# Cross-attention of a two-layer Perceiver block: another load order, a halved first normalisation, no flip matrix, and 8 of 13 row-sum columns formed on VectorE

## Chip, cores, metric

One Trainium2 chip, one core. The metric is the device time of one execution in microseconds (us), the median of the runs shown. Lower is better. TensorE is PE, VectorE is DVE, ScalarE is ACT, GpSimd is POOL, and SyncE is SP, which here only issues loads.

## What is computed

Two layers, each a cross-attention, a self-attention and a feed-forward part, each with a layer norm in front and a residual. The change touches the first cross-attention and one quantity that is formed beside it for the second.

```python
x = x + _L0_xattn_ref(_layernorm(x), ctx, ctx, ...)     # x: 16 x 64 x 512, ctx: 16 x 1601 x 512
...
x = x + _L1_xattn_ref(_layernorm(x), ctx, decay, W_in, b_in, W_out, b_out, gamma, beta)

def _L0_xattn_ref(x1, x2, x1_2, ...):
    energy = jnp.einsum('bcn,bmn->bcm', x1, x2)
    attn = jax.nn.softmax(energy, axis=-1)
    attn = attn / (RENORM_EPS + attn.sum(axis=1, keepdims=True))
    x_r = jnp.einsum('bcm,bmn->bcn', attn, x1_2)
    t = x1 - (jnp.einsum('oc,bcn->bon', conv_w, x_r) + conv_b[None, :, None])
    # batch norm over (batch, n), relu, + x1

def _L1_xattn_ref(Z, kv, decay, ...):
    K = sigmoid(decay)                       # s = K * s + x_t over the 1601 rows, all states averaged
    summary = mean over t of (states @ W_out.T + b_out)
```

The recurrence of the second cross-attention is linear and only the mean of its states is used. So the kernel needs, for each batch, one weighted sum of the 1601 context rows (512 numbers). The weight of a row is the sum of the powers of K that are left for it. This sum is called the row sum here. The same weights serve all batches.

## The kernel before

Everything is float32. The first cross-attention is the function `phase_a`. It works on 8 pairs of batches, since two batches of 64 queries fill 128 partitions. The context is read from memory twice: as transposed columns (`ctT`, three tiles of 512 context rows for both batches of the pair, 2 MB each, and `ctL`, the last 65 rows) for the energies, and as rows (`ctx`, 3 MB and 130 KB a batch, in three buffers) for the attention product and the row sum.

The order of the work is written out by hand. For the pair p, PE runs

- `columns(p, c)`, L596: the exponentials of the pair times the small matrix `cws` (convolution and normalisers), 13 blocks of 128 context rows in five groups of 3, 3, 3, 3 and 1. Each group goes into one of two PSUM banks. DVE takes it out (L450 to L453, `take_a2`), and PE may write a bank again once that is done.
- between these groups `energy(p + 1, c)`, L580: the energies of the next pair, chunk by chunk. A chunk needs its column tile.
- `weighted_sum(2p)`, L610: the row sum of a batch, 13 products of a 32-column stationary matrix `wz` with 128 context rows each, spread over four column groups of PE (block i goes to group i modulo 4).
- `attend(p)`, L623: 26 products with the context rows of both batches.
- `weighted_sum(2p + 1)`.

On DVE a pair is `take_a2(p)`, `soft_max(p + 1)` (the row maximum L434, and after ACT's exponential the matrix `cws`), and `take_out(p)` (the result of `attend`, with its statistics).

All large loads stand in one queue, SP's, which runs through them in order and waits where a buffer is not free: for the pair p the four column tiles, each once the energies of the pair p - 1 have read it, then the rows of the batches 2p and 2p + 1, each once `weighted_sum` and `attend` have read what is in its buffer:

```python
for b in (2 * p, 2 * p + 1):
    if b >= CS:                                   # CS = 3 buffers
        sp.wait_ge(s_ws, b - CS + 1)
        sp.wait_ge(s_out, (b - CS) // 2 + 1)      # L374: attend of an earlier pair has ended
```

Ahead of the first pair, x is loaded in two halves and normalised as a whole (statistics L399 to L404, square root on ACT, L408), transposed on PE (L557) and copied out by ACT (L513). The weights of the row sum come from a scan on DVE (L415, along one partition row of 1601 weights, which lies in `E`). PE turns them into columns (L564), and a product with a matrix `flip` reverses their order (L568).

After the last pair DVE combines the statistics, PE averages them (L639), ACT takes a square root and then writes the normalised result (L545).

Of the kernel before, what the change touches and what calls it, by code (L numbers as in the profile page):

```python
# [11 lines left out]
P = 128  # L12
# [51 lines left out]
def bc(ap, *shape):  # L64

    return ap.to_broadcast(list(shape))
# [186 lines left out]
def constants(nc, g):  # L253
# [3 lines left out]
    with nc.Block() as block:  # L257
        @block.gpsimd
        def _(pool):
            pool.memset(g.ident[:], 0.0).then_inc(used, 1)  # L260
            pool.memset(g.identb[:], 0.0).then_inc(used, 1)
            pool.memset(g.flip[:], 0.0).then_inc(used, 1)
# [4 lines left out]
            pool.wait_ge(used, 7)  # L267
            for m in (g.ident, g.identb):
# [3 lines left out]
            pool.affine_select(out=g.flip[:], in_=g.flip[:], compare_op=ALU.not_equal, fill=1.0, base=-(P - 1),  # L272
                               pattern=[[1, P]], channel_multiplier=1).then_inc(made, 1)

            for n, off in enumerate((-T, 0, T)):
                pool.affine_select(out=g.halves[:], in_=g.halves[:], compare_op=ALU.not_equal, fill=0.5, base=off,
                                   pattern=[[-1, P]], channel_multiplier=1).then_inc(made, 1)
                pool.wait_ge(made, 4 + n)
# [7 lines left out]
            pool.wait_ge(made, 9)  # L286
            pool.affine_select(out=g.quads[:], in_=g.quads[:], compare_op=ALU.is_ge, fill=0.0, base=3,
                               pattern=[[4, B]], channel_multiplier=-1).then_inc(made, 1)
            pool.wait_ge(made, 10)
# [3 lines left out]
def phase_a(nc, g, w):  # L293
# [10 lines left out]
    E = sb("E", [P, M + T - 1])  # L304
# [19 lines left out]
    wrev = colr[:, :, 0]  # L324
# [10 lines left out]
    s_xt, s_wz, s_wr, s_wp, s_wc = (sem(n) for n in ("xt", "wz_zero", "wrow", "wcol_psum", "wrev"))  # L335
    s_wf, s_w, s_wt = sem("wflip_psum"), sem("wcol"), sem("wtot")
# [16 lines left out]
    with nc.Block() as block:  # L353
        @block.sync
        def _(sp):
            xv = w["x"].rearrange("(a b) t n -> (b t) a n", b=2)
            for q in range(2):
                half = slice(q * NP // 2, (q + 1) * NP // 2)
                sp.dma_start(g.X[:, half, :], xv[:, half, :]).then_inc(s_x[q], 16)
            for p in range(NP):  # L360
                for c in range(4):
                    if p >= 1 and c < 3:
                        sp.wait_ge(s_ec, 4 * (p - 1) + c + 1)
                    if p >= 2 and c == 3:
                        sp.wait_ge(s_ec, 4 * (p - 1))
                    if c < 3:
                        sp.dma_start(ctT[:, c].rearrange("p h k n -> p (h k n)"), w["ctxT"][p, c]).then_inc(s_T[c], 16)
                    else:
                        sp.dma_start(ctL[:, p % 2].rearrange("p h k n -> p (h k n)"), w["ctxL"][p])\
                            .then_inc(s_T[3 + p % 2], 16)  # L370
                for b in (2 * p, 2 * p + 1):
                    if b >= CS:
                        sp.wait_ge(s_ws, b - CS + 1)
                        sp.wait_ge(s_out, (b - CS) // 2 + 1)  # L374
                    main = w["ctx"][b, 0:MF * P, :].rearrange("(p i) n -> p i n", i=MF)
                    sp.dma_start(ctx[:, b % CS, 0:MF, :], main).then_inc(s_C[b % CS], 16)
                    sp.dma_start(ctx[0:ML, b % CS, MF, :], w["ctx"][b, MF * P:M, :]).then_inc(s_C[b % CS], 16)

        @block.gpsimd
        def _(pool):  # L380
            pool.memset(cw[:], 0.0).then_inc(s_pch, 1)
            pool.memset(wrow[:, 0:T - 1], 0.0).then_inc(s_wz, 1)
            pool.memset(wz[:], 0.0).then_inc(s_wz, 1)

            for p in range(NP):
                pool.wait_ge(s_xn, p + 1)
                pool.tensor_tensor(g.X[:, p, :], g.X[:, p, :], xt[:, p, :], ALU.add).then_inc(s_xt, 1)
# [6 lines left out]
        def _(dve):  # L394
            ch = Chain(dve, s_dch)
            for p in range(NP):
                if p % (NP // 2) == 0:
                    dve.wait_ge(s_x[p // (NP // 2)], 16)
                nc.vector.bn_stats(st[:, p, :], g.X[:, p, :]).then_inc(s_stat, 1)  # L399
            dve.wait_ge(s_stat, NP)  # L400
            for p in range(NP):
                nc.vector.bn_aggr(mv[:, p, :], st[:, p, :]).then_inc(s_stat, 1)
            dve.wait_ge(s_stat, 2 * NP)
            nc.vector.tensor_scalar(sd[:], mv[:, :, 1], LN_EPS, None, ALU.add).then_inc(s_stat, 1)  # L404
            dve.wait_ge(s_sd, 1)
            ch.link(nc.vector.reciprocal(rstd[:], sd[:]))
            for p in range(NP):
                nc.vector.tensor_scalar(xt[:, p, :], g.X[:, p, :], mv[:, p, 0:1], rstd[:, p:p + 1],  # L408
                                        ALU.subtract, ALU.mult).then_inc(s_xn, 1)
# [4 lines left out]
            dve.wait_ge(s_wz, 1)  # L414
            nc.vector.tensor_tensor_scan(wrow[:, T - 1:], bc(kk[:, 0:1], P, M), bc(g.ones[:, 0:1], P, M), 0.0,  # L415
                                         ALU.mult, ALU.add).then_inc(s_wr, 1)
            dve.wait_ge(s_wr, 1)
            nc.vector.tensor_reduce(g.wtot[:], wrow[:, T - 1:], AX.X, ALU.add).then_inc(s_wt, 1)
            dve.wait_ge(s_wp, 1)
            nc.vector.tensor_copy(wrev, wsb[:, 0:MT]).then_inc(s_wc, 1)  # L420
            dve.wait_ge(s_wf, 1)
            dve.wait_ge(s_wz, 2)
            nc.vector.tensor_copy(wz[:, :, 0], wsb[:, 16:16 + MT]).then_inc(s_w, 1)

            def soft_max(p):
                if p == 0:
                    dve.wait_ge(s_xt, NP)
# [30 lines left out]
            def take_out(p):  # L458
                dve.wait_ge(s_out, p + 1)
# [5 lines left out]
            dve.wait_ge(s_xnt, NP)  # L465
            soft_max(0)
            for p in range(NP):
# [31 lines left out]
        def _(act):  # L499
# [7 lines left out]
            act.wait_ge(s_stat, 2 * NP + 1)  # L507
            nc.scalar.activation(sd[:], sd[:], ACT.Sqrt).then_inc(s_sd, 1)
# [7 lines left out]
            def exponential(p):  # L516
# [3 lines left out]
                else:  # L520
                    act.wait_ge(s_wt, 1)
                    act.wait_ge(s_wp, 1)
# [11 lines left out]

            exponential(0)
# [15 lines left out]
        def _(pe):  # L551
            for p in range(NP):
# [6 lines left out]
            pe.wait_ge(s_xnc, NP)  # L559

            pe.wait_ge(s_wr, 1)
            for i in range(MT):
                first, step = (T - 1 + M - 1 - i - MF * (P - 1), MF) if i < MF else (0, 1)
                last = nc.tensor.matmul(wsb[:, i:i + 1], wrow[0:1, first:first + step * (P - 1) + 1:step],  # L564
                                        g.ones[0:1, 0:1], start=True, stop=True)
            last.then_inc(s_wp, 1)
            pe.wait_ge(s_wc, 1)
            nc.tensor.matmul(wsb[:, 16:16 + MT], g.flip[:], wrev, start=True, stop=True).then_inc(s_wf, 1)  # L568

            def energy(p, c):  # L570
# [4 lines left out]
                if c == 0 and p >= 1:  # L575
                    pe.wait_ge(s_exp, p)
# [23 lines left out]
            def weighted_sum(b):  # L600
# [6 lines left out]
                for i in range(MT):  # L607
# [3 lines left out]
                                            start=(i < 4), stop=(i + 4 >= MT))  # L611
# [14 lines left out]

            for c in range(4):
                energy(0, c)
            for p in range(NP):
# [5 lines left out]
                weighted_sum(2 * p)  # L635
                attend(p)
                weighted_sum(2 * p + 1)
# [283 lines left out]
def phase_c(nc, g, w, tern):  # L921
# [49 lines left out]
    with nc.Block() as block:  # L971
# [32 lines left out]
        def _(dve):  # L1004
# [75 lines left out]
            V.tensor_copy(wsT[:].rearrange("p k n -> p (k n)"), yo[1][:, 0:KC * B]).then_inc(s_wsc, 1)  # L1080
# [732 lines left out]
def layout(a, np):  # L1813
# [12 lines left out]
    c = a["ctx_2048"]  # L1826
# [20 lines left out]
def build(nc, w, out):  # L1847
    with ExitStack() as mem:
# [5 lines left out]
        g.quads = sb("quads", [4 * B, B])  # L1854
# [36 lines left out]
```

## Time and profile before

| | us |
|---|---|
| median of 3 runs (lowest, highest) | 1358.02 (1356.89, 1360.35) |
| the profiled execution | 1355.99 |
| its span, first to last instruction | 1354.3 |
| `phase_a` within it: up to L639 on PE | 401.44 |
| busy: PE, DVE, ACT, POOL | 1134.4, 607.2, 394.3, 66.6 |

All spans and starts below are counted from the first instruction of the profiled execution. Its time is 1.7 us longer than its span. Busy times are sums over the whole program, so what a stage waits for has to be read from that stage's own rows.

### The profile page before, as it was taken

Reading aid. Unit: us, or ns where it says so; the run is one execution under the profiler, and the core shown is the slowest. Engines: PE = TensorE matmul, PEld = TensorE weight load, DVE = VectorE, ACT = ScalarE, POOL = GpSimd, SP = SyncE. Lnnn points to the kernel's source line nnn. Section 1 sums busy time; section 2 is a strip of 40 time slices with the busy share of each in tenths; the row PEclk is TensorE's granted clock in tenths of the full one; section 3 lists DMA queues with packets and bytes.
Section 4 is the critical chain, followed back from the end, with each engine's and each line's share of the span. In section 5 each row is a group of like instructions: output and inputs, shape, how many; then the busy total and the mean of one; then the engine's idle time right before and its main releaser. Section 6 shows DMA issues by size and latency. Waiting matters only on the chain. (4 is left out here: it accounts for less than half of the span.)

```text
span 1354.3 us, 14595 instructions
## 1 busy us (share of the span) xinstructions
PE 1134.4 (84%) x5667; PEld 691.6 (51%) x5682; DVE 607.2 (45%) x1267; ACT 394.3 (29%) x629; POOL 66.6 (5%) x83
## 2 busy tenths in 40 slices
PE   2888669668885999999967764789977999999997
PEld 1422223222233766666643332565544788888886
DVE  5221112112125345344356897498973544444443
ACT  2000000000013656544337772133332222222221
POOL 4000000000001000000000026100000000000000
PEclk9798889779897899999988997679987999999999
DMA  7946955875626013000010000400001111111001
GB/s 307 381 164 280 378 221 223 344 288 213 277 99 249 0 63 125 1 1 0 1 57 0 1 1 0 172 1 1 1 1 47 47 47 47 47 47 48 0 0 63
DMA packets 18116, 143.62 MB, mean 106 GB/s; under 512 B 3216, under 2 KB 3216, under 8 KB 11264
## 3 DMA queue, kind: packets, MB, share of 16 engines
q1 hardware_dynamic: 17136, 142.52, 26.5%
q8 instruction: 46, 0.75, 0.2%
q10 hardware_dynamic: 912, 0.17, 0.1%
q14 instruction: 22, 0.18, 0.0%
HBM read 140.45 MB, written 2.10 MB: 105 GB/s over the span
## 5 line engine op out<-in xcount | busy, mean ns | idle before, releaser
L580 PE MATMUL a_en<-a_ctT,a_xnT 128*64 128x512 f32 x384 | 102.7, 686 | 69.6 <-DMA a_ctT<-in_ctxT 69.6
L1705 DVE TENSOR_TENSOR f_hl<-f_hp,f_hh 128x512 fp32r<-128x512 f32 x36 | 24.9, 692 | 163.2 <-ACT f_hh L1743 163.2
L580 PEld LDWEIGHTS a_en<-a_ctT,a_xnT 128*64 128x64 f32 x384 | 29.2, 158 | 126.9 <-DMA a_ctT<-in_ctxT 71.0
L623 PE MATMUL a_out<-a_ctx,a_a 128*64 128x512 f32 (+1 forms) x416 | 91.1, 594 | 0.0
L1734 ACT ACTIVATE f_sa<-f_a 128x512 f32<-128x512 f32 x36 | 21.5, 598 | 233.3 <-PE f_a L1756 233.3
L450 DVE TENSOR_SCALAR a_colr<-a_ring 128x6 f32<-128x6 f32 (+1 forms) x40 | 6.4, 160 | 173.0 <-PE a_ring L596 172.9
L523 ACT ACTIVATE a_E<-a_en,a_nmax 128x1601 f32<-128x1601 f32 x8 | 12.8, 1596 | 225.8 <-DVE a_nmax L434 225.8
L773 DVE TENSOR_REDUCE b_nmax<-b_sc 128x1 f32<-128x512 f32 x64 | 44.2, 691 | 70.0 <-PE b_sc L882 70.0
L900 PEld LDWEIGHTS b_av<-b_vT,b_wT 128*128 128x128 f32 x512 | 62.7, 193 | 22.6 <-ACT b_wT L826 19.3
L900 PE MATMUL b_av<-b_vT,b_wT 128*128 128x64 f32 x512 | 71.2, 283 | 0.0
L819 ACT ACTIVATE b_wts<-b_sc,b_nmax 128x512 f32<-128x512 f32 x64 | 44.0, 687 | 63.6 <-DVE b_nmax L773 63.6
L1756 PE MATMUL f_y<-exp_wh,f_hh 128*128 128x512 f32 x144 | 58.2, 404 | 3.6 <-DVE X L1693 3.0
L623 PEld LDWEIGHTS a_out<-a_ctx,a_a 128*64 128x64 f32 (+1 forms) x416 | 29.2, 137 | 61.5 <-issue 61.5
L1756 PE MATMUL f_a<-f_xnT,exp_wh 128*128 128x512 f32 x144 | 56.8, 395 | 1.6 <-ACT f_xnT L126 1.6
L610 PE MATMUL a_wsb<-a_ctx,a_wz 128*32 128x512 f32 (+1 forms) x416 | 58.0, 596 | 0.0
L1756 PE MATMUL f_y<-exp_wh,f_hl 128*128 128x512 f32 x144 | 56.5, 393 | 0.0
L1756 PE MATMUL f_y<-exp_wl,f_hh 128*128 128x512 f32 x144 | 56.5, 393 | 0.0
L1756 PE MATMUL f_a<-f_xnT,exp_wl 128*128 128x512 f32 x144 | 56.5, 392 | 0.0
L1756 PE MATMUL f_a<-f_xnL,exp_wh 128*128 128x512 f32 x144 | 56.5, 392 | 0.0
L1756 PE MATMUL f_b<-f_xnT,exp_wh 128*128 128x512 f32 x144 | 56.0, 389 | 0.0
L1756 PE MATMUL f_b<-f_xnL,exp_wh 128*128 128x512 f32 x144 | 56.0, 389 | 0.0
L1756 PE MATMUL f_b<-f_xnT,exp_wl 128*128 128x512 f32 x144 | 56.0, 389 | 0.0
(316 smaller groups left out, 2127.3 us busy)
## 6 DMA issues: line engine op xcount, KB each, us to landing
a_ctT<-in_ctxT SPq DMA_DIRECT2D x24, 2048.0 KB, 19.8
a_ctx<-in_ctx SPq DMA_DIRECT2D x16, 3072.0 KB
exp_raw<-in_m SPq DMA_DIRECT2D x27, 512.0 KB, 4.5
b_tern_raw<-in_f SPq DMA_DIRECT2D x4, 2048.0 KB, 7.2
a_ctL<-in_ctxL SPq DMA_DIRECT2D x8, 260.0 KB, 24.5
a_ctx<-in_ctx SPq DMA_DIRECT2D x16, 130.0 KB
X<-in_x SPq DMA_DIRECT2D x2, 1024.0 KB, 8.8
e_wqkv<-in_wqkv SPq DMA_DIRECT2D x1, 1536.0 KB, 6.5
```

Of the source, the lines that this page charges most:

```text
L450: ch.link(nc.vector.tensor_scalar(r, v[:, :, 128:130], 1e-9, None, ALU.add))
L523: nc.scalar.activation(E[:, 0:M], en[:, 0:M], ACT.Exp, bias=nmax[:, 0:1], accum_out=rsum[:, 0:1])\
L580: last = nc.tensor.matmul(en[h * T:(h + 1) * T, 512 * c:512 * c + chunk_cols(c)], xnT[:, k, b * T:(b + 1) * T], moving(p, h, c, k), start= ...
L610: last = nc.tensor.matmul(wsb[32 * q:32 * q + 32, :], wz[0:rows, i, :], ctx[0:rows, b % CS, i, :], start=(i < 4), stop=(i + 4 >= MT))
L623: last = nc.tensor.matmul(out[h * T:(h + 1) * T, :], a2[0:rows, i, h * T:(h + 1) * T], ctx[0:rows, (2 * p + h) % CS, i, :], start=(i == 0) ...
L773: nc.vector.tensor_reduce(nmax[:, u % 4:u % 4 + 1], sc[u % 2][:], AX.X, ALU.max, negate=True)\
L819: nc.scalar.activation(wts[:, u % 2, :], sc[u % 2][:], ACT.Exp, bias=nmax[:, u % 4:u % 4 + 1], accum_out=rsum[:, u % 4:u % 4 + 1]).then_in ...
L900: last = nc.tensor.matmul(av[u % 2][:, 0:T], wT[:, u % 3, f, :], vT[:, p % 2, f, h * T:(h + 1) * T], start=(f == 0), stop=(f == KC - 1))
L1705: V.tensor_tensor(hl[:, j % 2, c, :], hp[:, u % 2, :], hh[:, j % 2, c, :].bitcast(F32), ALU.subtract)\
L1734: A.activation(sa[:, u % 2, :], pa[u % 2][:], ACT.Silu).then_inc(s_sa, 1)
L1756: last = nc.tensor.matmul(out, a, b, start=(n == 1), stop=(n == 3 * len(parts)))
```

## The change

Five edits, all in `phase_a` and where its results are read:

- The host lays the context out with its rows reversed, so the weights are used in the order in which the scan makes them. The matrix `flip` is gone. The weights reach the 128 partitions through memory: ACT stores the row of 1601 weights, waits, and loads it as columns (`wc`), and DVE copies these into `wz` after the first softmax.
- x is normalised in two halves, the second half of x is loaded behind the first column tile, and PE puts the transposes between the first energies.
- SP's queue has another order. The column tiles of a pair stand ahead of rows that are needed later.
- The row sum is split. DVE forms the blocks 0 to 7 (the column tiles 0 and 1) from the transposed context: an elementwise product of a 128x512 tile with the weights, whose sum along the row goes to `wacc`. There are 16 of these for a pair, one after the other, 8 ahead of the third group of `take_a2` and 8 ahead of the fourth. PE keeps the blocks 8 to 12. A column tile 0 or 1 may now be loaded again only when these sums have read it too. The second cross-attention adds both parts (one more small addition).
- The last pair's second `weighted_sum` stands ahead of `attend`. POOL adds the normalised x into X only when all of it is there.

```diff
@@ SP
+            def load_columns(p, c):
+                if p >= 1 and c < 3:
+                    sp.wait_ge(s_ec, 4 * (p - 1) + c + 1)
+                if p >= 1 and c < 2:
+                    sp.wait_ge(s_wv, 16 * (p - 1) + 8 * (c + 1))
...
+            load_x(0)
+            load_columns(0, 0)
+            load_x(1)
+            for c in range(1, 4):
+                load_columns(0, c)
+            load_rows(0)
+            for c in range(4):
+                load_columns(1, c)
+            load_rows(1)
+            load_rows(2)
             for p in range(NP):
                 for c in range(4):
...
-                for b in (2 * p, 2 * p + 1):
-                    if b >= CS:
-                        sp.wait_ge(s_ws, b - CS + 1)
-                        sp.wait_ge(s_out, (b - CS) // 2 + 1)
...
+                    if p + 2 < NP:
+                        load_columns(p + 2, c)
+                for b in (2 * p + 3, 2 * p + 4):
+                    if b < 2 * NP:
+                        load_rows(b)
@@ DVE
+            def weighted_columns(p, c):
...
+                dve.wait_ge(s_T[c], 16 * (p + 1))
+                for h in range(2):
+                    for k in range(KC):
+                        b = 2 * p + h
+                        n = 16 * p + 8 * c + 4 * h + k
+                        if n >= 1:
+                            dve.wait_ge(s_wv, n)
+                        nc.vector.scalar_tensor_tensor(junk[:], ctT[:, c, h, k, :], 1.0, wb[:, c, :], ALU.mult, ALU.mult,
+                                                       accum_out=g.wacc[:, k, b, c:c + 1]).then_inc(s_wv, 1)
...
                 for c in range(5):
+                    if c in (2, 3) and p + 1 < NP:
+                        weighted_columns(p + 1, c - 2)
...
             dve.wait_ge(s_xnt, NP)
+            for c in range(2):
+                weighted_columns(0, c)
             soft_max(0)
+            spread_weights()
@@ ACT
+            act.wait_ge(s_wr, 1)
+            act.dma_start(wline.rearrange("(o m) -> o m", o=1), wrow[0:1, :]).then_inc(s_wl, 16)
+            act.wait_ge(s_wl, 16)
+            act.dma_start(wc[:, 0:MF], wline[0:MF * P].rearrange("(p i) -> p i", i=MF)).then_inc(s_wc, 16)
@@ PE
-                for i in range(MT):
+                for i in range(8, MT):
...
+            transpose_x(0)
             for c in range(4):
                 energy(0, c)
+                for p in range(2 * c + 1, min(2 * c + 3, NP)):
+                    transpose_x(p)
...
                 weighted_sum(2 * p)
+                if p == NP - 1:
+                    weighted_sum(2 * p + 1)
                 attend(p)
-                weighted_sum(2 * p + 1)
+                if p < NP - 1:
+                    weighted_sum(2 * p + 1)
```

SP's queue at its start, before (X is x, a_ctT a column tile, a_ctL the last 65 columns, a_ctx the rows of one batch in two transfers):

```order
L359 DMA X<-in_x 128x4x512 x2
L367 DMA a_ctT<-in_ctxT 128x4096 x3
L369 DMA a_ctL<-in_ctxL 128x520
L376 DMA a_ctx<-in_ctx 128x6144
L377 DMA a_ctx<-in_ctx 65x512
L376 DMA a_ctx<-in_ctx 128x6144
L377 DMA a_ctx<-in_ctx 65x512
L367 DMA a_ctT<-in_ctxT 128x4096 x3
```

The same place in the changed kernel:

```order
L358 DMA X<-in_x 128x4x512
L368 DMA a_ctT<-in_ctxT 128x4096
L358 DMA X<-in_x 128x4x512
L368 DMA a_ctT<-in_ctxT 128x4096 x2
L370 DMA a_ctL<-in_ctxL 128x520
L378 DMA a_ctx<-in_ctx 128x6144
L379 DMA a_ctx<-in_ctx 65x512
L368 DMA a_ctT<-in_ctxT 128x4096 x3
L370 DMA a_ctL<-in_ctxL 128x520
L378 DMA a_ctx<-in_ctx 128x6144
L379 DMA a_ctx<-in_ctx 65x512
L378 DMA a_ctx<-in_ctx 128x6144
```

The second pair's column tiles moved ahead of the rows of the second batch, and the same shift by one holds for all later pairs.

DVE in a pair from the second group of `take_a2` on, in the changed kernel (a_wb holds the weights, wacc the sums). Before, the two rows of L461 are not there:

```order
L500 TENSOR_TENSOR a_a2<-a_ring1,a_colr 128x3x64 x2
L461 SCALAR_TENSOR_TENSOR a_junk,wacc<-a_ctT,a_wb 128x512 x8
L497 TENSOR_SCALAR a_colr<-a_ring0 128x6
L498 RECIPROCAL a_colr<-a_colr 128x6
L500 TENSOR_TENSOR a_a2<-a_ring0,a_colr 128x3x64 x2
L461 SCALAR_TENSOR_TENSOR a_junk,wacc<-a_ctT,a_wb 128x512 x8
L497 TENSOR_SCALAR a_colr<-a_ring1 128x6
L498 RECIPROCAL a_colr<-a_colr 128x6
L500 TENSOR_TENSOR a_a2<-a_ring1,a_colr 128x3x64 x2
L497 TENSOR_SCALAR a_colr<-a_ring0 65x2
```

So the last two full groups and the short one, which `attend` waits for, stand behind 16 new instructions.

## Rows read from the trace of the kernel before

**Rows 1.** PE in order of time: start, us, line, what, in brackets its wait.

```profile
25.76 0.66 PE L557 MATMUL a_ring<-ident,a_xt 128*128 128x128 f32 x4 [0.49 <-DVE a_xt L408]
...
42.37 12.02 PE L580 MATMUL a_en<-a_ctT,a_xnT 128*64 128x512 f32 x48
...
59.10 2.97 PE L596 MATMUL a_ring<-a_cws,a_E 128*128 128x130 f32 x12 [4.25 <-DVE a_cws L439]
...
94.11 1.61 PE L596 MATMUL a_ring<-a_cws,a_E 128*128 128x130 f32 x12
106.79 5.36 PE L580 MATMUL a_en<-a_ctT,a_xnT 128*64 128x512 f32 x16 [11.08 <-DMA a_ctT<-in_ctxT]
...
122.41 3.62 PE L610 MATMUL a_wsb<-a_ctx,a_wz 128*32 128x512 f32 x26
125.96 11.38 PE L623 MATMUL a_out<-a_ctx,a_a 128*64 128x512 f32 x52
...
378.43 1.61 PE L596 MATMUL a_ring<-a_cws,a_E 128*128 128x130 f32 x12
...
401.44 0.38 PE L639 MATMUL a_out<-a_bn,halves 128*128 128x2 f32 x2
```

**Rows 2.** The waits of SP's queue: total us, times, longest.

```profile
SPq L374 <- PE a_out L623: 292.7, 7, 43.9
```

**Rows 3.** SP's queue in order of time.

```profile
91.55 1.66 SPq L367 DMA_DIRECT2D a_ctT<-in_ctxT  x3
...
375.04 0.34 SPq L376 DMA_DIRECT2D a_ctx<-in_ctx  x1
```

**Rows 4.** Stretches: us, busy by engine (PE, PEld, DVE, ACT, POOL), clock, DMA share, GB/s.

```profile
140.00:160.00 20.00, 9.01 (x40) 3.75 (x34) 1.86 (x8) 0.60 (x1) 0.00 (x0) 0.74 1.00 418
188.00:198.00 10.00, 1.19 (x11) 1.00 (x9) 1.86 (x8) 0.29 (x1) 0.00 (x0) 0.71 0.99 393
340.00:360.00 20.00, 16.05 (x78) 5.99 (x78) 2.39 (x11) 0.00 (x0) 0.00 (x0) 0.77 1.01 428
```

**Rows 5.** The same view where the last rows land.

```profile
384.00:385.00 1.00, 1.00 (x16) 0.29 (x12) 0.19 (x2) 0.00 (x0) 0.00 (x0) 1.00 0.45 154
```

**Rows 6.** DVE in order of time, ahead of the first pair.

```profile
13.60 2.47 DVE L399 BATCH_NORM_STATS2 st<-X 128x6 f32<-128x512 f32 x4 [13.60 <-DMA X<-in_x]
16.59 2.47 DVE L399 BATCH_NORM_STATS2 st<-X 128x6 f32<-128x512 f32 x4 [0.51 <-DMA X<-in_x]
...
54.97 1.83 DVE L434 TENSOR_REDUCE a_nmax<-a_en 128x1 f32<-128x1601 f32 x1 [12.17 <-PE a_en L580]
```

**Rows 7.** DVE in order of time, in the feed-forward part.

```profile
734.36 0.75 DVE L1013 SCALAR_TENSOR_TENSOR c_xr<-c_xn,c_c,c_g 128x512 f32<-128x512 f32 x1
...
737.77 2.28 DVE L1031 CUSTOM_DVE_ANT_0 c_hh<-c_hh,c_g 128x2048 f32<-128x2048 f32 x1
739.98 0.08 DVE L1031 DVE_READ_ACCUMULATOR2_ANT c_c<- 128x1 f32 x1
740.10 0.16 DVE L1034 RECIPROCAL c_c<-c_c 128x1 f32<-128x1 f32 x1
```

**Rows 8.** DVE in order of time: two groups of `take_a2`.

```profile
95.15 0.17 DVE L450 TENSOR_SCALAR a_colr<-a_ring 128x6 f32<-128x6 f32 x1 [3.00 <-PE a_ring L596]
...
96.53 0.62 DVE L453 TENSOR_TENSOR a_a<-a_ring,a_colr 128x192 f32<-128x192 f32 x2
```

**Rows 9.** ACT and DVE in order of time, at both ends of `phase_a`.

```profile
20.20 1.28 ACT L510 ACT_TABLE_LOAD   x1
...
398.00 0.75 DVE L460 SCALAR_TENSOR_TENSOR a_xt<-a_xt,a_vec,a_out 128x512 f32<-128x512 f32 x1 [13.81 <-PE a_out L623]
...
400.11 0.16 DVE L476 TENSOR_TENSOR a_bn<-a_bn 128x1 f32<-128x1 f32 x1
...
402.71 1.28 ACT L542 ACT_TABLE_LOAD   x1 [0.56 <-ACT a_wrow_out L530]
...
405.02 5.75 ACT L545 ACTIVATE a_ctT<-a_xt,a_bn 128x512 f32<-128x512 f32 x8 [0.81 <-DVE a_bn L486]
```

More of the change, by code:

```diff
@@ L355, in _, with load_x @@
         def _(sp):
-            xv = w["x"].rearrange("(a b) t n -> (b t) a n", b=2)
-            for q in range(2):
+            def load_x(q):
+                xv = w["x"].rearrange("(a b) t n -> (b t) a n", b=2)
                 half = slice(q * NP // 2, (q + 1) * NP // 2)
                 sp.dma_start(g.X[:, half, :], xv[:, half, :]).then_inc(s_x[q], 16)
+            def load_columns(p, c):
[3 more added lines that the diff above has]
+                    sp.wait_ge(s_wv, 16 * (p - 1) + 8 * (c + 1))
+                if p >= 2 and c == 3:
+                    sp.wait_ge(s_ec, 4 * (p - 1))
+                if c < 3:
+                    sp.dma_start(ctT[:, c].rearrange("p h k n -> p (h k n)"), w["ctxT"][p, c]).then_inc(s_T[c], 16)
+                else:
+                    sp.dma_start(ctL[:, p % 2].rearrange("p h k n -> p (h k n)"), w["ctxL"][p])\
+                        .then_inc(s_T[3 + p % 2], 16)
@@ L395, in _, with statistics, normalise @@
             ch = Chain(dve, s_dch)
[L396 to L409, printed above, removed]
+            H = NP // 2
+            def statistics(q):
+                dve.wait_ge(s_x[q], 16)
+                for p in range(q * H, (q + 1) * H):
+                    nc.vector.bn_stats(st[:, p, :], g.X[:, p, :]).then_inc(s_stat, 1)
+                dve.wait_ge(s_stat, (2 * H + 1) * q + H)
+                for p in range(q * H, (q + 1) * H):
+                    nc.vector.bn_aggr(mv[:, p, :], st[:, p, :]).then_inc(s_stat, 1)
+                dve.wait_ge(s_stat, (2 * H + 1) * q + 2 * H)
+                half = slice(q * H, (q + 1) * H)
+                nc.vector.tensor_scalar(sd[:, half], mv[:, half, 1], LN_EPS, None, ALU.add).then_inc(s_stat, 1)
+            def normalise(q):
+                half = slice(q * H, (q + 1) * H)
+                dve.wait_ge(s_sd, q + 1)
+                ch.link(nc.vector.reciprocal(rstd[:, half], sd[:, half]))
+                for p in range(q * H, (q + 1) * H):
+                    nc.vector.tensor_scalar(xt[:, p, :], g.X[:, p, :], mv[:, p, 0:1], rstd[:, p:p + 1],
+                                            ALU.subtract, ALU.mult).then_inc(s_xn, 1)
+            statistics(0)
+            normalise(0)
+            statistics(1)
+            normalise(1)
             dve.wait_ge(s_k, 1)
@@ L458, in take_out @@
             def take_out(p):
+                dve.wait_ge(s_xt, p + 1)
                 dve.wait_ge(s_out, p + 1)
@@ L465, in _ @@
             dve.wait_ge(s_xnt, NP)
+            for c in range(2):
+                weighted_columns(0, c)
             soft_max(0)
+            spread_weights()
             for p in range(NP):
@@ L506, in _ @@
                     act.dma_start(vec[h * T:(h + 1) * T, n:n + 1], src.rearrange("(c o) -> c o", o=1)).then_inc(s_cw, 16)
-            act.wait_ge(s_stat, 2 * NP + 1)
-            nc.scalar.activation(sd[:], sd[:], ACT.Sqrt).then_inc(s_sd, 1)
+            for q in range(2):
+                act.wait_ge(s_stat, (q + 1) * (NP + 1))
+                half = slice(q * NP // 2, (q + 1) * NP // 2)
+                nc.scalar.activation(sd[:, half], sd[:, half], ACT.Sqrt).then_inc(s_sd, 1)
             act.wait_ge(s_d, 16)
@@ L551, in _, with transpose_x @@
         def _(pe):
-            for p in range(NP):
+            def transpose_x(p):
                 pe.wait_ge(s_xn, p + 1)
```

95 lines of the change are left out of this document (45 added, 50 removed).

## The prediction, made before the changed kernel was run

> **What bounds the kernel now.** I read first the page's busy times, then the PE instructions of `phase_a` in order of time, then the waits and issues of SP's queue, then stretches of the DMA engines, and last the rows of DVE that resemble the new instruction. The page's chain of waits starts from the last instruction and does not reach `phase_a`, so the bound has to be read from its own rows.
>
> In [rows 1] a pair begins where `columns` starts: 59.10, 94.11, and so on to 378.43 for the last. The first pair takes 35.0 us without a wait of PE. The six after it take (378.43 - 94.11) / 6 = 47.4 us each. The difference stands in front of the first energy chunk: 11.08 us for a column tile, and then a chunk of 5.36 us, where three chunks together took 12.02 us ahead of the first pair. So PE is idle about 11 us a pair and slow for a moment after it.
>
> Why is the tile late? SP's queue waits 292.7 us in seven pieces at L374, for `attend` [rows 2]. Behind that wait stand the next column tiles, though the energies that free them ended long before: in the second pair they are issued at 91.55 [rows 3], with 3.3 MB of rows in front of them, and PE wants them at 95.7. While they come, the DMA engines are busy throughout, at 393 to 428 GB/s [rows 4]. After that they stand still. A pair needs 2 x (3072 + 130) + 3 x 2048 + 260 KB = 13.1 MB, which at 418 GB/s is 31.4 us of the 47.4. Neither PE (35.0) nor the DMA (31.4) is full; the order of the queue makes them take turns.
>
> **The change part by part: a pair.** Three chains now run beside each other, and the longest sets the time of a pair.
>
> - *DMA.* The column tiles of the pair after next are issued as soon as the energies (and for two tiles DVE) have read them, and the rows behind `attend` have a whole pair to arrive. At 418 GB/s: 31.4 us. Ends of the range: 393 GB/s gives 33.4, 428 gives 30.7 [rows 4].
> - *PE.* 13 blocks of the row sum take 3.62 us [rows 1]. They go over four column groups, at most 4 in one; 5 blocks have at most 2 in one, so half the time is my value, 1.8, and 5/13 of it, 1.4, the lower end. Two a pair: 35.0 - 3.6 = 31.4 us.
> - *DVE.* `attend` waits for the whole of `take_a2`, which now holds the 16 new instructions. From the start of `columns` to the first group 95.15 - 94.11 = 1.0 us, two groups take 97.15 - 95.15 = 2.0 [rows 8], two more 2.0, and the short one 0.7 (an estimate from its width). That is 5.7 us + 16 d, where d is the time of one new instruction. Then `attend` 11.4 and the second row sum 1.8 [rows 1]. The pair takes 18.9 + 16 d.
>
> *What d is.* The trace before has no such instruction. The nearest two read two float32 tiles from SBUF: L1013, the same operation over 512 elements without a sum, 0.75 us, and L1031, a product with a sum along the row over 2048, which takes 740.10 - 737.77 = 2.33 us with its 0.08 us accumulator read [rows 7]. Between them lie 1.53 us for 1536 elements, 1.0 ns an element, so L1031 with its sum costs hardly more than L1013 would at that length. The lower end is a quarter of L1031, 0.58; the upper end is L1013 with an accumulator read and the 0.05 us handover that follows L1031 on top, 0.88. I take 0.75, L1013's own time, which has the same operation and width. The DVE chain is then 18.9 + 12.0 = 30.9 us. With a smaller d it would no longer be the longest, so the lower end changes nothing in a pair.
>
> The Trainium skill, in Vector Engine (DVE) Microarchitecture Reference, section Points that are easy to get wrong, says that a scalar_tensor_tensor with two sources in SBUF that are not bf16 runs at half its rate, as no port is left to read the accumulator. L1031 also reads two float32 sources with an accumulator and is not halved; whether the built-in operation is, no row here shows.
>
> So the three chains are 31.4, 31.4 and 30.9 us. As they wait for each other at several places, I take 31.6. That is seven pairs (59.10 to 378.43, 319.3 us before) in 221.2: **-98.1 us**.
>
> **The start.** The second half of x, which landed at 16.59 [rows 6], now has a 2.1 MB tile in front: 5.0 us later, 21.6. Before, 20.20 + 1.28 + 0.20 - 16.59 = 5.1 us went from there to the end of ACT's exponential of the decay [rows 9]; half the aggregations save 0.3, so it ends at 26.4. ACT's copies of the transposed x stand behind it in ACT's order, and so the halved normalisation gains nothing there. First copy done at 27.2. PE has been idle and runs the first chunk at about 5.4 us [rows 1]; then come seven transposes at 0.66, two chunks at 4.0, the tail at 0.7, and a tenth for each handover: 46.7. There DVE, which waits for the last transpose, starts its first 16 sums: 12.0 us, to 58.7. The scan, the copies of the weights and their way through memory (started by ACT behind its last copy) lie under these 12 us; the POOL additions lie ahead. Without that cover the way through memory would cost its two transfers in a row. From the maximum to `columns` it takes 59.10 - 54.97 = 4.1 us [rows 1, 6], so `columns` starts at 62.8 instead of 59.10: **+3.7 us**. The removed products with the weights and `flip` (which stood ahead of the first energies at 42.37) are paid back by this wait. Meanwhile SP's queue stands, as the next pair's first tile waits for DVE's first 8 sums; that tile is issued at 52.7 and lands at about 60, ahead of its use at 64.7.
>
> **The last pair.** Its rows are issued at the end of the `attend` before it. Alone they take from 375.04 to about 384.5 [rows 3, 5], 9.5 us. The pair starts 1.8 us behind that `attend`, so the last rows are there 7.8 us after its start; the second row sum 1.8, `attend` 11.4, DVE's statistics 2.4 (398.00 to 400.27) [rows 9]: 23.4 us to L639 against 401.44 - 378.43 = 23.0: **+0.4 us**. ACT has now copied the last row sum before `attend`, so its 1.28 us table load at 402.71 can run ahead of the wait for the square root, as the table load for the first square root did: from L639 to L545 3.6 us become 2.3, **-1.3 us**. The additional sum in the second cross-attention (0.2 us) and the removed set-up of `flip` cancel.
>
> Sum: -98.1 + 3.7 + 0.4 - 1.3 = -95.3. The profiled execution of 1355.99 becomes 1260.7, and as it lies 2.0 below the median of the runs, I predict **1263 us**.
>
> **The rivals.**
>
> - *DVE longer, d = 0.88.* For it: the accumulator read may not overlap. Pair 33.0 us, +1.4 x 7 and 2.1 at the start: 1275. At d = 1.0 it is 1290.
> - *The DMA engines keep only 393 GB/s* when loads, PE and DVE all touch SBUF without a pause. Pair 33.4 us: +12.6, 1276.
> - *Half rate of the new instruction.* d = 0.75 + 0.51 = 1.26. Against it L1031. Pair 39.1 us: +7.5 x 7 + 8.2, 1324. This is the rule of Vector Engine (DVE) Microarchitecture Reference in the Trainium skill.
> - *The loads stay late.* Tiles 0 and 1 are now also held by DVE, and everything behind them in SP's queue with them. If PE kept its 11 us of waiting, only the shorter row sums would be left, about 3.6 x 8 = 29 us: 1329. Against it: DVE has read tile 1 about 16 us into a pair (1.0 + 2.0 + 6.0 + 1.0 + 6.0), the energies that need it again come 38 us in (a pair and 6.5), and two tiles transfer in 10.
> - *Slower than before.* The sums stand in series on DVE and in front of `attend`, 16 x 8 = 128 of them in all. The gain of 95 us is used up at d = 0.75 + 95 / 128 = 1.5 us. At 1.6 the kernel takes 1371. Against it: twice the nearest row.
>
> **How the numbers follow.** Forecast 0.55, longer DVE 0.20, slower DMA 0.10, half rate 0.07, late loads 0.04, slower 0.03, something else 0.01. The range reaches from 1250 (428 GB/s and so 0.7 less a pair, the chains of PE and DVE as much shorter with five blocks at 1.4 us and a smaller d, the start 3 us earlier with d = 0.58) to 1290 (d = 1.0) and holds the first three. Measurement tells 0.3% (4 us) from no change; all cases but the last two are faster by more than that: faster 0.96, same 0.01, slower 0.03.
>
> **What the changed profile would show.** Right: pairs of 31 to 32 us on PE, no DMA wait of more than 1 us at the energies, DMA above 0.9 busy from 60 to 270 us, L461 at 0.7 to 0.8 us from start to start, `columns` of the first pair near 63 and L639 near 307. Wrong: L461 above 0.9, a wait of PE at `attend` for `take_a2` of several us, the wait at L374's successor still followed by a wait of the energies, or a first pair that starts later than 66.

## The result, and the profile after

The changed kernel takes **1272.1 us**, the median of 4 runs (1268.23 to 1277.76), where the kernel before takes 1358.72 on the same chip (4 runs, 1356.89 to 1360.35). The ratio is 0.9366, with a 95% interval of 0.9328 to 0.9404. So the kernel became 6.3% faster, and the time is 9 us above the forecast of 1263 and inside its range. The profiled execution is the longest of the four, 1277.76 us with a span of 1276.0.

The page of the changed kernel, its busy times and the GB/s of its 40 slices (31.9 us each):

```profile
PE 1101.7 (86%) x5383; PEld 681.8 (53%) x5398; DVE 692.2 (54%) x1528; ACT 393.5 (31%) x630; POOL 65.6 (5%) x80
...
DMA  7599999972600120000100004000010111111001
GB/s 302 231 418 409 408 404 400 401 291 104 262 3 23 54 123 1 1 1 2 60 1 1 0 1 183 1 1 1 1 50 1 50 50 50 50 50 50 1 1 66
```

PE gave up 33 us of work and DVE took on 85. The DMA engines, which came and went before, are at 9 from the third slice to the eighth, and what they move falls from 418 to 400 GB/s on the way.

PE in order of time, in the changed kernel (L646 is `columns`, L630 the energies, L660 the row sum, L673 `attend`, L696 the averaging; these rows answer to [rows 1]):

```profile
59.73 2.94 PE L646 MATMUL a_ring<-a_cws,a_E 128*128 128x130 f32 x12 [16.20 <-DVE a_cws L484]
...
91.86 1.61 PE L646 MATMUL a_ring<-a_cws,a_E 128*128 128x130 f32 x12
93.40 3.65 PE L630 MATMUL a_en<-a_ctT,a_xnT 128*64 128x512 f32 x16
...
106.87 1.91 PE L660 MATMUL a_wsb<-a_ctx,a_wz 128*32 128x512 f32 x10
109.89 11.38 PE L673 MATMUL a_out<-a_ctx,a_a 128*64 128x512 f32 x52 [1.12 <-DMA a_ctx<-in_ctx]
...
290.70 1.61 PE L646 MATMUL a_ring<-a_cws,a_E 128*128 128x130 f32 x12
...
299.69 3.56 PE L660 MATMUL a_wsb<-a_ctx,a_wz 128*32 128x512 f32 x10 [2.50 <-DMA a_ctx<-in_ctx]
303.19 11.38 PE L673 MATMUL a_out<-a_ctx,a_a 128*64 128x512 f32 x52
317.02 0.59 PE L696 MATMUL a_out<-a_bn,halves 128*128 128x2 f32 x2 [2.45 <-DVE a_bn L527]
```

The pairs begin at 59.73, 91.86 and so on to 290.70: seven pairs in 231.0 us, 33.0 each, where it was 319.3 before. The wait in front of the energies, 11 us a pair, is gone. A smaller one stands in front of `attend`, for the rows: 12.3 us in six of the pairs.

The same stretch by pair, the first five and the seventh (columns as in [rows 4]):

```profile
59.73:91.86 32.13, 32.13 (x162) 12.63 (x163) 18.94 (x57) 2.17 (x3) 0.00 (x0) 0.93 1.00 415
91.86:123.04 31.18, 30.06 (x163) 11.93 (x162) 18.85 (x57) 2.77 (x4) 0.00 (x0) 1.00 1.01 413
123.04:157.34 34.30, 31.75 (x163) 12.47 (x162) 18.84 (x57) 2.77 (x4) 0.00 (x0) 0.95 1.01 408
157.34:188.99 31.65, 30.06 (x163) 11.95 (x162) 18.84 (x57) 2.77 (x4) 0.00 (x0) 1.00 1.01 403
188.99:224.71 35.72, 32.88 (x163) 12.32 (x162) 18.85 (x57) 2.77 (x4) 0.00 (x0) 0.90 1.01 403
...
255.90:290.70 34.80, 31.76 (x164) 12.45 (x163) 18.85 (x57) 2.77 (x4) 0.00 (x0) 0.95 0.68 268
```

PE's own work in a pair is 30.06 us at full clock. What a pair takes beyond that is waiting and the lower clock that follows it (0.90 to 0.95). DVE is busy 18.8 of 33 us. The DMA engines are busy throughout until the seventh pair (0.68), where the last batch's rows are issued only behind `attend`, at 289.01. The five pairs from 91.86 to 255.90 take 32.8 us each. 13.1 MB in that time are 400 GB/s, and the windows show 401 to 413 at a share of 1.01.

DVE at the start, and SP's queue (they answer to [rows 6, 3]):

```profile
43.57 0.69 DVE L461 SCALAR_TENSOR_TENSOR a_junk<-a_ctT,a_wb 128x512 bf16<-128x512 f32 x1 [7.14 <-PE a_ring L615]
44.19 0.08 DVE L461 DVE_READ_ACCUMULATOR a_junk<-a_ctT,a_wb 128x1 f32 x1
44.31 0.69 DVE L461 SCALAR_TENSOR_TENSOR a_junk<-a_ctT,a_wb 128x512 bf16<-128x512 f32 x1
...
55.52 1.83 DVE L479 TENSOR_REDUCE a_nmax<-a_en 128x1 f32<-128x1601 f32 x1
```

```profile
10.61 2.85 SPq L379 DMA_DIRECT2D a_ctx<-in_ctx  x1
49.50 6.72 SPq L368 DMA_DIRECT2D a_ctT<-in_ctxT  x3
```

One of the new instructions takes 44.31 - 43.57 = 0.74 us from start to start with the read of its accumulator. DVE waits 7.14 us for PE's last transpose, then does 16 of them, and the row maximum starts at 55.52, about where it was before. Between 10.61 and 49.50 SP issues nothing. So the DMA engines run dry in this stretch of the changed kernel, with a share of 0.13:

```profile
36.00:50.00 14.00, 7.54 (x56) 3.74 (x52) 6.51 (x18) 2.77 (x5) 4.76 (x4) 0.90 0.13 50
```

### The profile page after: what moved, and what is told of

Same layout as the page of the kernel before. It is cut to its first block and busy times, and to the rows that moved or that the text cites. A ratio compares the mean times of both kernels' runs of the same rounds, so it can differ in the third digit from the quotient of the medians.

```text
span 1276.0 us, 14325 instructions
## 1 busy us (share of the span) xinstructions
PE 1101.7 (86%) x5383; PEld 681.8 (53%) x5398; DVE 692.2 (54%) x1528; ACT 393.5 (31%) x630; POOL 65.6 (5%) x80
## 5 line engine op out<-in xcount | busy, mean ns | idle before, releaser
L673 PE MATMUL a_out<-a_ctx,a_a 128*64 128x512 f32 (+1 forms) x416 | 97.3, 626 | 12.3 <-DMA a_ctx<-in_ctx 12.3
L630 PE MATMUL a_en<-a_ctT,a_xnT 128*64 128x512 f32 x384 | 90.1, 612 | 8.4 <-ACT a_xnT L566 8.4
L461 DVE SCALAR_TENSOR_TENSOR a_junk<-a_ctT,a_wb 128x512 bf16<-128x512 f32 x128 | 88.4, 690 | 11.1 <-PE a_ring L615 7.1
L673 PEld LDWEIGHTS a_out<-a_ctx,a_a 128*64 128x64 f32 (+1 forms) x416 | 34.9, 144 | 75.5 <-issue 70.7
L957 PEld LDWEIGHTS b_av<-b_vT,b_wT 128*128 128x128 f32 x512 | 62.8, 193 | 22.6 <-ACT b_wT L883 19.3
L576 ACT ACTIVATE a_E<-a_en,a_nmax 128x1601 f32<-128x1601 f32 x8 | 12.8, 1596 | 142.7 <-DVE a_nmax L479 142.7
L630 PEld LDWEIGHTS a_en<-a_ctT,a_xnT 128*64 128x64 f32 x384 | 26.1, 140 | 54.6 <-issue 52.2
L508 DVE SCALAR_TENSOR_TENSOR a_xt<-a_xt,a_vec,a_out 128x512 f32<-128x512 f32 x8 | 6.0, 747 | 89.2 <-PE a_out L673 89.2
```

What stands on the lines that cost most here:

```text
L461: nc.vector.scalar_tensor_tensor(junk[:], ctT[:, c, h, k, :], 1.0, wb[:, c, :], ALU.mult, ALU.mult, accum_out=g.wacc[:, k, b, c:c + 1]).th ...
L508: nc.vector.scalar_tensor_tensor(xt[:, p, :], xt[:, p, :], vec[:, 0:1], out[:], ALU.subtract, ALU.subtract).then_inc(s_oc, 1)
L576: nc.scalar.activation(E[:, 0:M], en[:, 0:M], ACT.Exp, bias=nmax[:, 0:1], accum_out=rsum[:, 0:1])\
L630: last = nc.tensor.matmul(en[h * T:(h + 1) * T, 512 * c:512 * c + chunk_cols(c)], xnT[:, k, b * T:(b + 1) * T], moving(p, h, c, k), start= ...
L673: last = nc.tensor.matmul(out[h * T:(h + 1) * T, :], a2[0:rows, i, h * T:(h + 1) * T], ctx[0:rows, (2 * p + h) % CS, i, :], start=(i == 0) ...
L957: last = nc.tensor.matmul(av[u % 2][:, 0:T], wT[:, u % 3, f, :], vT[:, p % 2, f, h * T:(h + 1) * T], start=(f == 0), stop=(f == KC - 1))
```

## The experiments

The theory after the result was that the DMA engines are what bounds the pairs, at about 400 GB/s, and that the new order of the queue alone brings the gain. (The expectations call this theory D.) The rivals were that the shorter row sum on PE brings a part of it, and that DVE's chain, with the 16 new instructions ahead of `attend`, sets the 33 us. Each ratio is to the kernel before, run beside it (medians 1357.62 and 1356.99 us, 7 and 9 runs).

**Only the new order of the queue**, the rest as before, all 13 blocks of the row sum on PE:

```diff
+            for c in range(4):
+                load_columns(0, c)
+            load_rows(0)
+            for c in range(4):
+                load_columns(1, c)
+            load_rows(1)
+            load_rows(2)
             for p in range(NP):
                 for c in range(4):
...
+                    if p + 2 < NP:
+                        load_columns(p + 2, c)
+                for b in (2 * p + 3, 2 * p + 4):
+                    if b < 2 * NP:
+                        load_rows(b)
```

> The kernel before with the new order of column tiles and rows in SP's queue and nothing else (13 blocks of the row sum on PE, x first, as before). Theory D (a pair is bound by the DMA engines once the order is mended): PE has 34 to 35 us of work a pair and the DMA 32.5, so pairs of 34 to 35 us, no DMA wait above 1 us in front of the energies, first pair at 59 us: about 1358 - 6 x 12.7 = 1282 us. Rival (the order gains little without the sums on DVE, since the tiles come late anyway): pairs above 43 us, about 1335 us.

Measured: 1273.95 us (1267.16 to 1276.53, 4 runs), ratio 0.9373 [0.9341, 0.9406]. The order alone gives as much as the whole change; the changed kernel and this one can't be told apart. Two pairs of it by stretch:

```profile
60.28:95.34 35.06, 35.06 (x194) 12.80 (x194) 8.14 (x25) 2.26 (x3) 0.00 (x0) 0.95 1.01 414
...
162.19:195.62 33.43, 33.43 (x196) 12.27 (x195) 8.11 (x25) 2.86 (x4) 0.00 (x0) 1.00 1.00 397
```

Here PE is busy for the whole of each pair and waits for nothing: 35.06 us in the first, at a granted clock of 0.95, and 33.4 in each of the others, at full clock. That is less than the 34 to 35 us expected, and the time is 8 us below the expected 1282. The DMA engines are at 1.00 as well, until the seventh pair. Both are full.

**All of the change but the order**, which is the old one from the first pair on:

```diff
             load_rows(0)
-            for c in range(4):
-                load_columns(1, c)
             load_rows(1)
-            load_rows(2)
-            for p in range(NP):
+            for p in range(1, NP):
                 for c in range(4):
-                    if p + 2 < NP:
-                        load_columns(p + 2, c)
-                for b in (2 * p + 3, 2 * p + 4):
-                    if b < 2 * NP:
-                        load_rows(b)
+                    load_columns(p, c)
+                for b in (2 * p, 2 * p + 1):
+                    load_rows(b)
```

> The changed kernel with the old order of column tiles and rows from the first pair on; all else as changed. Theory D: the 11 us wait in front of the energies comes back, only 3.7 us of PE work a pair are saved: pairs of 43 to 44 us, about 1330 us. Rival (the sums on DVE bring most of the gain): pairs below 38 us, about 1290 us.

Measured: 1338.42 us (1336.14 to 1345.04, 4 runs), ratio 0.9864 [0.9836, 0.9892]. Its waits on PE, and one pair:

```profile
PE a_en L625 <- DMA a_ctT<-in_ctxT: 77.0, 7, 13.2
```

```profile
137.84:182.84 45.00, 31.68 (x163) 11.59 (x163) 19.12 (x57) 2.77 (x4) 0.00 (x0) 0.85 0.72 291
```

PE does 31.7 us of work in a pair of 45.0 and waits about 12.8 us for a column tile, a little longer than before, since it now gets there earlier. The other edits without the order (the split row sum among them) are worth 19 us, the order alone 84, and all together 85. In the kernel as changed, the gain of the other edits is inside that of the order. The run with the first pair on PE, below, shows that they can add to it.

**Without DVE's sums** (blocks 0 to 7 of the row sum are left out; `wacc` is zero):

```diff
-                if p >= 1 and c < 2:
-                    sp.wait_ge(s_wv, 16 * (p - 1) + 8 * (c + 1))
...
             def weighted_columns(p, c):
...
+                pass
```

> The changed kernel without DVE's 16 sums a pair and without the waits of SP for them; blocks 0 to 7 of the row sum are left out. Theory D: pairs stay at 32 to 33 us, since DMA is the bound and not DVE; the first pair starts 11.7 us earlier (at 48) and the next tiles are issued earlier: about 1260 us. Rival (DVE's chain in front of attend sets the pair): pairs drop to 30.5 to 31 us, about 1246 us.

Measured: 1255.3 us (1253.6 to 1257.58, 4 runs), ratio 0.9245 [0.9227, 0.9264]. The sums cost 17 us, but not in the pairs' own chain. The edit also takes out SP's wait for them, and the second pair's first column tile is issued at 32.18 instead of 49.50. The first pair starts at 51.96 instead of 59.73, and the seven pairs take 223.3 us. Two of its windows by pair show why they are only 8 us shorter:

```profile
84.54:114.53 29.99, 29.99 (x164) 11.22 (x163) 8.11 (x25) 2.77 (x4) 0.00 (x0) 1.00 1.01 399
...
208.68:245.17 36.49, 32.92 (x164) 12.32 (x163) 8.11 (x25) 2.77 (x4) 0.00 (x0) 0.91 1.01 406
```

At first PE sets the pace, at 30 us, with rows that were loaded ahead. Then that lead is used up, and the pairs wait for rows (up to 3.39 us in front of `attend`) with a DVE that has next to nothing to do. So DVE's chain is not what holds a pair at 33 us. The start holds another wait, ACT in order of time:

```profile
43.64 0.49 ACTq L577 DMA_DIRECT2D wline<-a_E  x1
48.67 0.35 ACTq L579 DMA_DIRECT2D a_wc<-wline  x1
...
49.61 1.60 ACT L564 ACTIVATE a_E<-a_en,a_nmax 128x1601 f32<-128x1601 f32 x1 [5.38 <-DMA wline<-a_E]
```

ACT's exponential stands behind the weights' way through memory. The prediction had this way hidden under the 16 sums, and without that cover 5.38 us of it come to light.

**Fewer bytes**: rows are loaded for the first three batches only, and the later ones compute with them.

```diff
-                for b in (2 * p + 3, 2 * p + 4):
-                    if b < 2 * NP:
-                        load_rows(b)
...
-                pe.wait_ge(s_C[b % CS], 32 * (b // CS + 1))
+                pe.wait_ge(s_C[b % CS], 32)
```

> The changed kernel with rows loaded for the first three batches only; all later batches read these, so their results are of other data. 6.5 MB a pair instead of 13.1. Theory D: pairs drop to the next chains, 30.5 to 31.2 us, the last pair loses its wait of 2.5 us for rows: about 1254 us. Rival (DVE's chain sets the pair): pairs stay at 33 us, about 1269 us.

Measured: 1252.61 us (1251.03 to 1253.25, 4 runs), ratio 0.9222 [0.9209, 0.9236], 19.5 us less than the changed kernel. One pair of it:

```profile
154.32:184.62 30.30, 30.06 (x163) 11.23 (x162) 18.85 (x57) 2.77 (x4) 0.00 (x0) 1.00 0.56 218
```

PE and DVE do exactly what they do in the changed kernel, the same 30.06 and 18.85 us, and the pair is 30.30 us. The pairs give 231.0 - 214.5 = 16.5 us and the last pair 26.3 - 22.9 = 3.4, and these are about the whole difference. The edit takes away the waits for free row buffers together with the bytes. That it is the bytes follows from the changed kernel's windows above, where the DMA engines are at a share of 1.01 while PE waits. So the bytes hold the changed kernel at 33.0. With fewer of them DVE's chain is next, and PE right behind it: `attend` waits 0.24 us for the last group of `take_a2`.

```profile
171.47 11.38 PE L667 MATMUL a_out<-a_ctx,a_a 128*64 128x512 f32 x52 [0.24 <-DVE a_a L494]
```

**The changed kernel once more**, run beside the three below:

> The changed kernel once more, for comparison with the three beside it: 1272 us, pairs of 33.0 us on average.

Measured: 1272.16 us (1269.56 to 1272.83, 5 runs), ratio 0.9378 [0.9358, 0.9399]. Its first pair begins at 60.30 and its averaging (L696) at 316.72, within 0.6 us of the first profile; the pairs take 32.9 us on average.

**DVE's first sums without their wait**: they no longer stand behind PE's last transpose, which only the softmax needs.

```diff
-            dve.wait_ge(s_xnt, NP)
             for c in range(2):
                 weighted_columns(0, c)
+            dve.wait_ge(s_xnt, NP)
             soft_max(0)
```

> DVE's first 16 sums start before it waits for the last transpose (at 36.4 instead of 43.6 us). Theory D with the DMA idle at the start as the next loss (it stands from about 36 to 50 us): the second pair's first tile is issued at 42.4 instead of 49.5, the first pair starts at about 52.6, the pairs stay at 32 to 33 us: 7 us faster than the changed kernel, about 1265 us. Rival (the pairs are set by PE and DVE and the DMA engines only keep up): the start gains 7 us as well, but the pairs drop below 31 us as the DMA lies ahead, 1258 us or less.

Measured: 1263.75 us (1261.94 to 1268.01, 4 runs), ratio 0.9324 [0.9301, 0.9348], about 8 us below the changed kernel. Compared with the changed kernel run beside it, the sums start 7.9 us earlier, the first pair starts at 55.82, 4.5 us earlier, and the next column tile is issued at 45.58, also 4.5 us earlier. But L696 stands at 316.01, only 0.7 us earlier: in this profile the seven pairs took 231.9 us instead of 230.0, and the last one 28.3 instead of 26.5, at a granted clock of 0.88 instead of 0.94. Behind L696 this execution takes 945.4 us and the other 951.6, in the same code. So 6.2 of the 6.9 us between the two profiles lie where the edit changes nothing. The time came out as expected, but it is not shown that it did so in the expected way; how much of the 8 us is the edit's stays open. Why the first pair gains 4.5 us and not 7.9, DVE and then POOL in order of time:

```profile
36.23 1.27 DVE L461 SCALAR_TENSOR_TENSOR a_junk<-a_ctT,a_wb 128x512 bf16<-128x512 f32 x1
37.43 0.08 DVE L461 DVE_READ_ACCUMULATOR a_junk<-a_ctT,a_wb 128x1 f32 x1
37.54 1.64 DVE L461 SCALAR_TENSOR_TENSOR a_junk<-a_ctT,a_wb 128x512 bf16<-128x512 f32 x1
...
42.59 0.69 DVE L461 SCALAR_TENSOR_TENSOR a_junk<-a_ctT,a_wb 128x512 bf16<-128x512 f32 x1
```

```profile
26.79 15.21 POOL L405 TENSOR_TENSOR X<-X,a_xt 128x512 f32<-128x512 f32 x8 [20.54 <-DVE a_xt L432]
```

The first four sums take 1.27 to 1.64 us each, the others 0.69. The four run beside POOL's additions of x, which end at 26.79 + 15.21 = 42.0. That costs 3.4 us. POOL is slower too: in the changed kernel run beside this one, where the sums come later, its additions took 13.87 us. The Trainium skill, in SBUF — State Buffer, section SBUF: two separate sides, says that a DVE instruction with two inputs in SBUF and a GpSimd instruction that reads SBUF lock each other out of a port that they share. These rows agree in that both engines are slower side by side; that the lock is the reason no run here shows.

**The first pair's row sum on PE**, all 13 blocks, and DVE's sums from the second pair on. SP's wait for DVE is one pair later.

```diff
-                if p >= 1 and c < 2:
-                    sp.wait_ge(s_wv, 16 * (p - 1) + 8 * (c + 1))
+                if p >= 2 and c < 2:
+                    sp.wait_ge(s_wv, 16 * (p - 2) + 8 * (c + 1))
...
-            for c in range(2):
-                weighted_columns(0, c)
...
-                for i in range(8, MT):
+                first = 0 if b < 2 else 8
+                for i in range(first, MT):
```

> The first pair's row sums are left to PE as before (13 blocks), DVE's sums begin with the second pair, and SP waits for one pair less of them. Theory D: the DMA engines run through from the start, as the second pair's first tile waits for the energies alone (32 us): 12 to 16 us faster than the changed kernel, about 1258 us, with pairs at 32 to 33 us once the loads are behind. Rival (PE and DVE set the pairs): the start gains 8 to 12 us, the first pair loses 3.7 us, about 1265 us.

Measured: 1259.56 us (1256.94 to 1260.81, 4 runs), ratio 0.9286 [0.9265, 0.9307]. This is the fastest kernel here that computes everything, 12.6 us below the changed one. Stretches of it:

```profile
36.00:50.00 14.00, 8.32 (x60) 4.02 (x56) 2.42 (x4) 3.25 (x6) 4.82 (x4) 0.96 1.00 410
...
119.08:149.37 30.29, 30.06 (x164) 11.22 (x163) 18.84 (x57) 2.77 (x4) 0.00 (x0) 1.00 1.01 404
...
210.63:246.77 36.14, 32.84 (x163) 12.27 (x162) 18.84 (x57) 2.77 (x4) 0.00 (x0) 0.91 1.01 401
```

The next column tiles are now issued at 32.91, and the DMA engines, which stood still from 36 to 50 us, work through at 410 GB/s. The work of PE and DVE in a pair is that of the changed kernel, but three pairs in a row now take 30.3 us and a fourth 31.0, on rows that came early. That lead is used up near the end, in one pair of 36.14. L696 is reached at 303.58 instead of 316.72, 13.1 us earlier, which is about the 14 us that the DMA engines no longer stand still. The rival's 1265 us lies above all four runs. The kernel is also 14.4 us below the order alone (1273.95), and the intervals of the two ratios don't overlap: once the loads begin early, the other edits do add to the order.

**x normalised as a whole**, both statistics first, then both halves:

```diff
             statistics(0)
-            normalise(0)
             statistics(1)
+            normalise(0)
             normalise(1)
```

> x is normalised as a whole again: both halves' statistics, then both halves' normalisation; the loads' order is as changed. By the prediction's step (ACT copies the first transposes only behind the second square root and the exponential, so the halves gain nothing): first energies and first pair within 0.5 us of the changed kernel, no difference in the time (1272 us). Rival (the halved normalisation brings the start forward): the first energies start 4 us or more later.

Measured: 1271.71 us (1267.03 to 1273.37, 5 runs), ratio 0.9374 [0.9352, 0.9395]. No difference to the changed kernel. The first energies start at 27.24 instead of 26.92, and the first pair at 61.21 instead of 60.30, a little more than the 0.5 us expected. The energies wait for ACT's copy of the transposed x, which stands behind the exponential of the decay whichever way x is normalised. The halved normalisation gains nothing that shows.

**One time that the runs with the new order and all bytes share.** It reaches from the issue of the second pair's first column tile to the averaging behind the last pair (L696, in other kernels the line that answers to it):

| kernel | tile issued, us | averaging, us | between, us |
|---|---|---|---|
| order alone | 48.75 | 319.36 | 270.6 |
| changed kernel, both profiles | 49.50, 50.06 | 317.02, 316.72 | 267.5, 266.7 |
| x normalised as a whole | 50.97 | 318.12 | 267.2 |
| DVE's first sums without their wait | 45.58 | 316.01 | 270.4 |
| without DVE's sums | 32.18 | 299.88 | 267.7 |
| first pair's row sum on PE | 32.91 | 303.58 | 270.7 |

PE's work in a pair is 33.4 us in one of these kernels and 30.06 in others, DVE's 18.85 or 8.11; the time between stays within 4 us. So the stage lasts as long as the loads do, from the moment at which SP may go on. The changed kernel's shorter row sum brings nothing over the order alone because its loads go on no earlier: the energies have read the tile by about 32 us, as the issue at 32.18 without the sums shows, but the sums hold it until 49.50.

## Why the prediction held, and where it was off

In the time of its profile, the changed kernel took 1277.76 - 1260.7 = 17.1 us more than the sum. By the sum's terms:

**The pairs, +9.8 us.** Predicted 31.6 us a pair, measured 33.0. The mechanism was right: the order of the queue made PE and the DMA engines take turns, and once mended the bytes set the time, with PE close behind. The step that failed is the rate in "At 418 GB/s: 31.4 us". The 418 was one stretch of 20 us [rows 4]. Over longer stretches the DMA engines of the kernel before made less, as two rows of its windows show, the second over the six waiting pairs (columns as in [rows 4]):

```profile
100.00:150.00 50.00, 35.27 (x194) 12.64 (x194) 8.11 (x25) 2.86 (x4) 0.00 (x0) 0.88 0.72 289
94.11:378.43 284.32, 214.71 (x1166) 76.82 (x1165) 48.70 (x150) 17.15 (x24) 0.00 (x0) 0.87 0.69 278
```

289 GB/s at a share of 0.72 are 401 at full share, 278 at 0.69 are 403, and 13.1 MB at 401 GB/s are 32.7 us. With that in place of 31.4 the pair would have been forecast at about 32.9 with the 0.2 us allowed for waiting, and the median at 1272. Along the queue it reads the same: the prediction has the second pair's tile issued at 52.7 and L639 at 62.8 + 221.2 + 23.4 = 307.4, 254.7 us later; in the profile it is 267.5, as the table above shows. (At the upper end, 428 GB/s, 13.1 MB are 30.6 us and not 30.7, which changes nothing.) The rival that came true in part is the slower DMA, given as 393 GB/s and 1276 us at a chance of 0.10. What the slowing from 415 to 400 GB/s within the stage comes from was not tried.

**PE and DVE.** PE's 31.4 us were 30.06. The 35.0 from which they were taken was the first pair, and that ran at a granted clock of 0.95:

```profile
59.10:94.11 35.01, 35.01 (x195) 13.60 (x195) 8.21 (x25) 2.26 (x3) 0.00 (x0) 0.95 0.46 184
```

At full clock the same work is 33.4, as the order alone shows. This gave the shorter row sum more weight than it has: by the prediction's terms a pair would have stayed at PE's 35.0 without it, 24 us in seven pairs, and the runs show no difference. DVE's d, the most uncertain value, was taken as 0.75 us and is 0.74. The half rate and the longer DVE did not happen. The Trainium skill's rule for the half rate, in Vector Engine (DVE) Microarchitecture Reference, section Points that are easy to get wrong, is not seen here: L461 reads two float32 tiles from SBUF, keeps a sum, and takes 0.69 us (it writes bfloat16). L1013, of that shape with a float32 result and no sum, takes 0.75 [rows 7], and so does L460, which has one of its two sources in PSUM [rows 9].

**The start, -3.1 us.** `columns` came at 59.73 instead of 62.8. The last transpose ended at 43.5 and not at 46.7, since the chunks of the energies took 3.65 us and not 4.0 and the transposes 0.55 and not 0.66. From there to `columns` it took 16.2 us, as worked out. What the prediction did not carry on is the price of SP's standing still there. It named the tile's late issue and found it in time for its use, which it was; but it meant 14 us without DMA in a stage that the DMA bounds. Its price falls into the pairs: with the tile issued at 32.91, the six pairs behind the first take 31.4 us each, at no higher rate. So the slower rate showed in full because the loads had no lead. This is the largest loss left in the changed kernel, as the run with the first pair on PE shows.

**The last pair, +2.9.** 26.3 us instead of 23.4. Its rows came 9.0 us after its start and not 7.8, and the row sum behind that wait took 3.56 us instead of 1.8, at a granted clock of 0.51. That this and the start all but cancel is luck.

**After L639, +0.1.** 319.43 - 317.02 = 2.4 us against 2.3. The table load runs under `attend`, at 304.45, as predicted.

**The rest of the program, +7.3**, predicted as unchanged. It is the same code but for one small addition. From L696 on the profiled execution takes 959.0 us, the other profile of the same kernel 951.6, and that of before 952.9. So this term belongs to the execution and not to the change. A part of it shows at the start of the next stage (first the one profile of the changed kernel, then the other):

```profile
331.00:344.00 13.00, 10.57 (x35) 7.31 (x36) 6.60 (x12) 2.39 (x4) 0.00 (x0) 0.50 1.01 422
```

```profile
331.00:344.00 13.00, 10.27 (x42) 6.70 (x43) 6.08 (x12) 2.82 (x5) 0.00 (x0) 0.85 1.01 423
```

In the one PE works at 0.50 of its clock, 1.2 GHz, for all of these 13 us; in the other it is granted 0.85 on average, and 7 more matmuls get done. What decides between them stays open.

Of the signs named ahead, these were right: no wait of the energies for a tile, DMA above 0.9 from 60 to 270 us, L461 at 0.7 to 0.8 us. Pairs of 31 to 32 us and L639 near 307 were not reached, in the main for the reason of the first point, and the first pair came 3 us earlier than said. In the other profile of the changed kernel, which is 9.4 us above the sum, the pairs are +8.8, the start -2.5 and the last pair +3.1; so the 9 us of the median are the pairs.

## What to carry to other kernels

Where loads and compute take turns, first mend the order of the queue, and then expect the time at which the fuller of the two is full: take the transfer rate from a whole period, as GB/s over the share, and not from its best stretch. Shortening an engine that stands beside a full DMA is worth little as long as the loads begin no earlier (here 30.1 instead of 33.4 us of PE in a pair, and no measurable time), and a wait at the start that keeps the queue from issuing comes back at the end (here 13 of 14 us). When one of two full resources is relieved, look at once for the new wait that holds up the other.

## What was not expected of the hardware

- A 128x512 product with a row sum on DVE takes 0.69 us, and up to 1.64 while POOL adds tiles of the same shape.
- A wait for rows can cost PE more than its length. The three longest waits of `attend` in the changed kernel, 2.55 to 3.04 us, were each followed by an `attend` of 13.08 to 14.20 us instead of 11.38, in pairs with a granted clock of 0.90 to 0.95; after waits of 1.59 us and less it took 11.38. The length of the wait alone does not decide it: in the kernel without DVE's sums one of 2.55 us was followed by 11.38. A row of the changed kernel, PE in order of time:

```profile
208.75 14.20 PE L673 MATMUL a_out<-a_ctx,a_a 128*64 128x512 f32 x52 [2.85 <-DMA a_ctx<-in_ctx]
```
